# A three-stage transformer block: engine loops written out with constant semaphore counts

## The edit

`tile_steps` calls the same step function for every tile with a Python integer; the attention loops of all engines become Python loops. Every count is then an integer, `compute_val` and the waits on `consts_ready` that stood with it go, in all places as in the first two hunks here. The loops inside the branch of the running maximum stay.

```diff
         def heads_in(eng, t, p, b):
 
-            count = eng.compute_val((b + 1) * (128 * SETS))
-            eng.wait_ge(consts_ready, 1)
+            count = (b + 1) * (128 * SETS)
             eng.wait_ge(o_out, count)
...
-        def tile_steps(eng, step):
+        def tile_steps(step):
 
 
             def peeled(t):
                 step(t, t // 2, t % 2, lambda k: 0 <= t + k < TILES)
 
-            for t in range(-2, 2):
-                peeled(t)
-            with eng.Fori(0, (TILES - 4) // 2) as i:
-                step(i * 2 + 2, i + 1, 0, lambda k: True)
-                step(i * 2 + 3, i + 1, 1, lambda k: True)
-            for t in range(TILES - 2, TILES + 2):
+            for t in range(-2, TILES + 2):
                 peeled(t)
...
-            with sp.Fori(0, BATCH - 1) as b:
+            for b in range(BATCH - 1):
                 for s in range(SETS):
                     n = b * SETS + s
...
-            with pool.Fori(0, ROUNDS // 2 - 1) as i:
+            for i in range(ROUNDS // 2 - 1):
                 for u in range(2):
                     masks(i * (2 * ATT_TILES) + u * ATT_TILES, DIAGONAL)
...
-            with act.Fori(0, ROUNDS // 2) as i:
+            for i in range(ROUNDS // 2):
                 for u in range(2):
                     for k in range(ATT_TILES):
                         w = i * (2 * ATT_TILES) + (u * ATT_TILES + k)
...
             def add_attention(t, src):
...
-                count = dve.compute_val(t + 1)
-                dve.wait_ge(consts_ready, 1)
+                count = t + 1
                 dve.wait_ge(x2_ready, count)
...
-            with pe.Fori(0, ROUNDS // 2 - 1) as i:
+            for i in range(ROUNDS // 2 - 1):
                 for u in range(2):
                     round_of(i * (2 * ATT_TILES) + u * ATT_TILES, i * 2 + u, u, True, i)
```

More of the change, by code:

```diff
@@ L278, in heads_in @@
         def heads_in(eng, t, p, b):
-            count = eng.compute_val((b + 1) * (128 * SETS))
-            eng.wait_ge(consts_ready, 1)
+            count = (b + 1) * (128 * SETS)
             eng.wait_ge(o_out, count)
             if counted(t):
-                count = eng.compute_val(t)
-                eng.wait_ge(consts_ready, 1)
+                count = t
                 eng.wait_ge(o_norm, count)
@@ L334, in gates_out @@
             def gates_out(S, t, p, reused):
-                count = sp.compute_val(t + 1)
-                sp.wait_ge(consts_ready, 1)
+                count = t + 1
                 sp.wait_ge(S.gT, count)
@@ L396, in step_a @@
                     gates_out(A, t + 1, 1 - p, there(-1))
-            tile_steps(sp, step_a)
+            tile_steps(step_a)
             sp.wait_ge(flag_ready, 1)
@@ L426, in round_in @@
             def round_in(b, s, n):
-                count = sp.compute_val((n + 1) * ATT_TILES)
-                sp.wait_ge(consts_ready, 1)
+                count = (n + 1) * ATT_TILES
                 sp.wait_ge(s_ready, count)
                 stack_in(b, s, s % 2, att_in[s % 2])
-                count = sp.compute_val(round_done(n))
-                sp.wait_ge(consts_ready, 1)
+                count = round_done(n)
                 sp.wait_ge(probs_free, count)
@@ L436, in sums_out @@
             def sums_out(b, s, n):
-                count = sp.compute_val(2 * n + 4)
-                sp.wait_ge(consts_ready, 1)
+                count = 2 * n + 4
                 sp.wait_ge(o_copied, count)
@@ L443, in inverses_out @@
             def inverses_out(b, s, n):
-                count = sp.compute_val(n + 1)
-                sp.wait_ge(consts_ready, 1)
+                count = n + 1
                 sp.wait_ge(l_inv, count)
@@ L485, in _ @@
             sums_out(BATCH - 1, SETS - 1, ROUNDS - 1)
-            tile_steps(sp, step_c)
+            tile_steps(step_c)
             sp.wait_ge(stored, 16 * TILES)
@@ L551, in deviation @@
             def deviation(done, normed, v, r, t):
-                count = pool.compute_val(t * 5 + 3)
-                pool.wait_ge(consts_ready, 1)
+                count = t * 5 + 3
                 pool.wait_ge(done, count)
@@ L570, in gated @@
             def gated(S, t, p, c):
-                count = pool.compute_val(t * CHUNKS + (c + 1))
-                pool.wait_ge(consts_ready, 1)
+                count = t * CHUNKS + (c + 1)
                 pool.wait_ge(S.h, count)
@@ L581, in low @@
             def low(S, t, p):
-                count = pool.compute_val(t + 1)
-                pool.wait_ge(consts_ready, 1)
+                count = t + 1
                 pool.wait_ge(S.hi, count)
@@ L598, in rotate @@
             def rotate(t, kind):
-                count = pool.compute_val(t * 2 + kind + 1)
-                pool.wait_ge(consts_ready, 1)
+                count = t * 2 + kind + 1
                 pool.wait_ge(part, count)
@@ L651, in heads @@
             def heads(t):
-                count = pool.compute_val((t + 1) * 32)
-                pool.wait_ge(consts_ready, 1)
+                count = (t + 1) * 32
                 pool.wait_ge(o_in, count)
@@ L671, in step_c @@
                     front_dev(C, t + 2)
-            tile_steps(pool, step_a)
+            tile_steps(step_a)
             def mask(base, c, u):
                 k, starts = 2 * c + u, DIAGONAL[c]
-                count = pool.compute_val(base + (k + RING + 1))
-                pool.wait_ge(consts_ready, 1)
+                count = base + (k + RING + 1)
                 pool.wait_ge(exp_done, count)
@@ L709, in _ @@
             heads(1)
-            tile_steps(pool, step_c)
+            tile_steps(step_c)
         @block.scalar
@@ L846, in _ @@
             act.wait_ge(x0_in, 16)
-            tile_steps(act, step_a)
+            tile_steps(step_a)
             act.wait_ge(flag_ready, 1)
@@ L886, in step_c @@
                     gates_T(C, t + 1)
-            tile_steps(act, step_c)
+            tile_steps(step_c)
         @block.vector
@@ L909, in moments @@
                 ins.then_inc(done, 1)
-                count = dve.compute_val(t * 5 + 1)
-                dve.wait_ge(consts_ready, 1)
+                count = t * 5 + 1
                 dve.wait_ge(done, count)
@@ L937, in top_two @@
                                   rb[:, :].unsqueeze(1).to_broadcast([P, SUB, EXPERTS]), ALU.add).then_inc(S.top, 1)
-                count = dve.compute_val(t * TOP + 1)
-                dve.wait_ge(consts_ready, 1)
+                count = t * TOP + 1
                 dve.wait_ge(S.top, count)
@@ L1158, in _ @@
             dve.wait_ge(x0_in, 16)
-            tile_steps(dve, step_a)
+            tile_steps(step_a)
             dve.wait_ge(magnitudes, TILES)
@@ L1204, in positive @@
                 dve.wait_ge(l_step, n + 1)
-            with dve.Fori(0, ROUNDS // 2 - 1) as i:
+            for i in range(ROUNDS // 2 - 1):
                 for u in range(2):
@@ L1265, in _ @@
             front_moments(C, 1)
-            tile_steps(dve, step_c)
+            tile_steps(step_c)
         @block.tensor
@@ L1409, in _ @@
             pe.wait_ge(small_in, 48)
-            tile_steps(pe, step_a)
+            tile_steps(step_a)
             pe.wait_ge(guard_step, 2)
@@ L1538, in step_c @@
                     gates_trans(C, t + 1)
-            tile_steps(pe, step_c)
+            tile_steps(step_c)
 _INS = ["L0_attn_x", "L0_attn_w_qkv", "L0_attn_w_o", "L0_attn_log_scale", "L0_ffn_router_w", "L0_ffn_router_b",
```

## The program it belongs to

```python
x = x + 0.5 * ffn(layernorm(x))      # top 2 of 8 routed experts + 2 shared, hidden 64
x = x + attn(layernorm(x))           # 16 heads of 8, rotary, causal softmax, w_o
x = x + 0.5 * ffn(layernorm(x))

def expert(xf, w1, w3, w2):
    return silu(xf @ w1) * (xf @ w3) @ w2
def ffn(x):
    gates = softmax(top-2 of x @ router_w + router_b)   # other logits are -inf
    return sum_e gates[e] * expert_e(x) + sum_s expert_s(x)
def attn(x):
    q, k, v = heads(x @ w_qkv); q, k = rotate(q), rotate(k)
    s = q @ k.T / sqrt(8), causal
    return (softmax(s) @ v) @ w_o
```

## The kernel as it stood

| | before |
|---|---|
| time, median of 3 | 647.77 us (646.72 to 650.13) |
| profiled execution, own time | 646.78 us |
| its span | 645.0 us |
| instructions | 13098 |
| PE busy | 544.8 us, 84% |
| VectorE busy | 437.9 us, 68% |
| ScalarE busy | 402.7 us, 62% |
| GpSimd busy | 287.6 us, 45% |
| instruction queues q8, q14 | 15 and 21 packets, 0.25 and 0.16 MB |

### Its profile

One profiled execution on the slowest core, in us unless ns is written; L12 is line 12 of the kernel. 1 busy time (PEld: TensorE's weight loads), 2 busy tenths in 40 slices (PEclk: granted clock), 3 DMA queues, 4 the chain that ended last, 5 costly groups with the idle time before them and its releaser, 6 DMA issues. The chain is left out here.

```text
span 645.0 us, 13098 instructions
## 1 busy us (share of the span) xinstructions
PE 544.8 (84%) x3890; PEld 333.1 (52%) x3890; DVE 437.9 (68%) x933; ACT 402.7 (62%) x602; POOL 287.6 (45%) x403
## 2 busy tenths in 40 slices
PE   3567786976977489999999999999999598788886
PEld 2456665865866333333333333333334477666776
DVE  5849999889887505555555555555556989888874
ACT  3327254335413389999999999999997333332231
POOL 6135567647637233333333333333334345445533
PEclk9978999988989669999999999999999989999999
DMA  8931456455465933333333333333322344342323
GB/s 222 266 74 42 100 177 186 112 180 170 128 195 174 366 116 107 114 114 114 114 114 114 114 114 114 114 114 114 115 51 50 99 116 124 100 108 89 74 74 84
DMA packets 50676, 81.64 MB, mean 127 GB/s; under 512 B 7505, under 2 KB 22225, under 8 KB 50641
## 3 DMA queue, kind: packets, MB, share of 16 engines
q1 hardware_dynamic: 48912, 78.09, 41.5%
q10 hardware_dynamic: 1728, 3.15, 1.5%
HBM read 49.50 MB, written 31.72 MB: 126 GB/s over the span
## 5 line engine op out<-in xcount | busy, mean ns | idle before, releaser
L864 ACT ACTIVATE pr<-ps 128x1024 f32<-128x1024 f32 x288 | 264.3, 1532 | 3.2 <-PE ps L1453 3.2
L691 POOL TENSOR_SCALAR_AFFINE_SELECT pr<-pr 128x256 f32<-128x256 f32 (+1 forms) x224 | 98.4, 456 | 160.3 <-ACT pr L864 156.3
L1472 PE MATMUL ps<-pr,vv 128*32 128x512 f32 (+3 forms) x1536 | 154.5, 498 | 1.1 <-POOL pr L691 1.1
L1453 PE MATMUL ps<-qst,kst 32*128 32x512 f32 (+2 forms) x768 | 131.2, 428 | 4.5 <-issue 2.4
L1453 PEld LDWEIGHTS ps<-qst,kst 32*128 32x128 f32 x768 | 64.2, 186 | 121.8 <-ACT pr L864 99.8
L762 ACT ACTIVATE tu<-ps 128x512 f32<-128x512 f32 x80 | 47.5, 594 | 105.8 <-PE ps L1280 104.4
L579 POOL TENSOR_TENSOR pr<-pr 128x512 f32<-128x512 f32 x64 | 81.7, 1287 | 45.0 <-DMA pr<-g_d 23.4
L1327 PE MATMUL ps<-w,pr 128*128 128x128 f32 x640 | 85.2, 282 | 19.5 <-POOL pr L579 19.3
L1198 DVE RECIPROCAL half<-half 128x1024 f32<-128x1024 f32 x15 | 98.3, 6553 | 0.5
L1327 PEld LDWEIGHTS ps<-w,pr 128*128 128x128 f32 x640 | 81.9, 197 | 26.3 <-POOL pr L579 16.6
L979 DVE SCALAR_TENSOR_TENSOR tu<-tu,ps 128x512 f32<-128x512 f32 x80 | 54.3, 679 | 28.5 <-ACT tu L762 28.3
(11 more groups left out here) (133 smaller groups left out, 696.5 us busy)
## 6 DMA issues: line engine op xcount, KB each, us to landing
pr<-g_d SPq DMA_DIRECT2D x32, 512.0 KB, 6.5
v_d<-vst SPq DMA_DIRECT2D x32, 256.0 KB, 2.3
qst<-qs_d SPq DMA_DIRECT2D x16, 512.0 KB, 3.5
kst<-ks_d SPq DMA_DIRECT2D x16, 512.0 KB, 4.3
vv<-v_d SPq DMA_DIRECT2D x16, 512.0 KB, 3.3
qs_d<-rh SPq DMA_DIRECT2D x16, 256.0 KB, 2.9
ks_d<-rh SPq DMA_DIRECT2D x16, 256.0 KB, 3.0
qs_d<-mrow SPq DMA_DIRECT2D x4, 512.0 KB, 6.2
```

Of the source, the lines that this page charges most:

```text
L691: ins = pool.affine_select(out=blocks, in_=blocks, compare_op=ALU.is_ge, fill=0.0, base=0, pattern=[[0, blocks.shape[1]], [1, P]], channel ...
L864: act.activation(pr[:, k % PROBS, :], psS[k % RING], ACT.Exp, scale=SCALE).then_inc(exp_done, 1)
L1453: ins = pe.matmul(psS[k % RING][:, h * TILE + at:h * TILE + at + n], kst[rows, p, kb * P:(kb + 1) * P], qst[rows, p, q:q + n], start=True, ...
L1472: ins = pe.matmul(psO[32 * g:32 * g + 32, h, q - h * TILE:q - h * TILE + w], vv[:, p, kb, g, :], pr[:, (2 * c + g // 2) % PROBS, x:x + w], ...
```

## On the chip

Change in run time: -0.62%.

| | before | after |
|---|---|---|
| time, median of 7 | 649.74 us (646.72 to 651.28) | 645.03 us (644.38 to 647.36) |
| ratio | | 0.9938, 95% interval 0.9914 to 0.9962 |
| profiled execution, own time | 646.78 us | 645.03 us |
| its span | 645.0 us | 643.3 us |
| its mean granted clock | 0.960 | 0.939 |

The change makes the kernel faster by 0.62%, which is 4.0 us of 649.74; the medians are 4.7 us apart. The profiled execution of before, 646.78 us, is as fast as the fastest of its seven timed ones, so the two traces are only 1.7 us apart. A gain of 6.4 us was forecast, and 4.0 us is what the ratio gives. The forecast started from 647.77 us, the median of the first three runs; from there to 645.03 us it is 2.7 us.

What follows compares the result with a forecast made beforehand. ScalarE's exponentials were taken to bound attention, and a ring of hand-overs with VectorE closest to full the expert stages. Eight looped steps at 0.8 us give 6.4 us, from 647.77 to 641.4 us, range 635 to 647.5.

Steps and rivals of the forecast that it cites:

- Attention gives nothing: Attention's eight unrolled round pairs: ScalarE's exponentials set the pace, register work and back edges are hidden, so no gain.
- The register work in front of waits: Expert stages, `hidden` in a looped step: 0.09 us for each of five chunks, 0.45 us.
- 0.8 us of each looped step in both expert stages: Four looped steps in each expert stage: `hidden` plus moments, top-two and gates, partly hidden; 8 times 0.8 is 6.4 us.
- somewhat more: First expert stage: a gain above 0.8 us per looped step, with less in the second; no separate size given.
- 18.93 busy microseconds of 22: First expert stage's step: VectorE is closest to full in the ring of hand-overs, 18.93 of 22 us busy.
- The way to the other side: Late fetches or VectorE beside GpSimd: 1.5 us at eight iterations, 12 us back, about 653 us; slower by over 0.5%: 0.11.

## Afterwards

### Why the prediction named the right direction and too large a gain

The result first: written out with constant counts, the kernel takes 645.03 us instead of 649.74, ratio 0.9938, or 4.0 us. The main cause is the second expert stage written out with constants. With that stage alone written out the kernel took 645.37 us against 649.77 beside it, ratio 0.9933; with the first stage alone written out 648.62 us, ratio 0.9983 with an interval that includes 1. Inside that stage the traces point to the run-time counts, and the whole times do not confirm it; more on this at the end.

- **Attention gives nothing.** Right. ScalarE's exponentials followed each other at 0.917 us before and after, with no gap at a loop's edge, and a program twice as long to fetch (31 packets on the instruction queue where there were 15) left no hole at a pair of rounds.
- **The register work in front of waits costs VectorE 0.09 us in `hidden` (two dependent instructions for each of a step's five chunks of hidden units), 0.45 us a step.** The cost is right, the number of places is not. In a looped step the second half came 0.80 us behind the first; with constants it comes 0.70 us behind; with register counts put back by another way and no back edge it is 0.81 us. But only three of the five chunks of a looped step show it. The other two stood at 0.71 to 0.73 us before the change already, and VectorE's queue ran 24 register operations between the halves for 40 looped chunks. So this term is 0.27 us.
- **0.8 us of each looped step in both expert stages, 6.4 us in all.** This is the step that failed, in its size and above all for the first stage. In the second stage a step gained 0.5 us: its four middle steps took 72.38 us before and 70.35 after. The whole second stage was 2.6 us shorter on the average of the profiled kernels, 111.29 against 113.86 us (one kernel, told of at the end, stands outside both averages). The rest of the 4.0 us was found in no one place. In the first stage, where "somewhat more" was expected because VectorE looked fuller, nothing shows: 152.64, 153.74 and 155.85 us in three profiles with its loops, 155.76 and 153.03 us in two without. In the two profiles of before and after its four middle steps even grew, from 91.74 to 96.52 us.
- **The whole.** That 645.03 us lies inside the range, 635 to 647.5 us, owes something to luck: 0.8 us was too much for a step of the second stage, the first stage gave nothing that shows, part of the gain has no place in the sum, and the sum started from 647.77 us, where the seven runs have 649.74.
- **Why the first stage gave nothing that shows.** The forecast read 18.93 busy microseconds of 22 as VectorE's own work. Part of it was waiting for GpSimd: two comparisons of 128x32 were booked with 2.44 us while GpSimd ran instructions of 1.29 us back to back, and with 0.29 us in steps where it didn't. With GpSimd's products and low parts in this stage cut from 512 to 64 columns, VectorE's busy time in the stage fell from 134.19 to 108.50 us and the stage from 152.64 to 122.79 us, and constant counts were then worth 0.56 us a step. With GpSimd's work whole and TensorE's clock held up, they were worth 0.19 us, and the part of the step from the residual to the gates stayed at 13.4 us with and without them. Against this stands that from the first to the eighth residual the stage gained about as much in both pairs, 2.0 us with the clock held and 1.8 us with GpSimd cut. So GpSimd's hold is shown, and that it alone took the gain is not. The Trainium skill (SBUF — State Buffer, "SBUF: two separate sides") says that GpSimd and certain VectorE instructions, among them those with two SBUF inputs against a GpSimd instruction that reads SBUF, lock one pair of ports for a whole instruction, and that the other engine is fully blocked. By that rule, the trace agrees: the comparison has two SBUF inputs and GpSimd's products read SBUF, while `hidden`, with one input in PSUM, kept its 0.68 us beside the same GpSimd products.
- **What was not in the forecast at all: TensorE's clock.** In the first stage TensorE waits 3.2 us of a step for the gates, before the change and after it, and its granted clock falls to 0.50, the 1.2 GHz level, by the matmuls behind the wait. In the two profiles this lasts 3.3 us in most middle steps before and 6.8 us after. That is no effect of the change: with the second stage alone written out the first stage's loops are as they were, and a step has 6.8 us of low clock and takes 24.62 us; with the first stage alone written out it has 3.3 us and takes 23.95 us. With nine matmuls that compute nothing put around this wait the clock stayed at 1.00, and the kernel took 644.28 us with loops and 640.66 us written out. The part of a step behind the gates fell from 10.32 to 9.24 us and from 10.70 to 8.99 us. So the low clock costs 1.1 to 1.7 us of a step, more than constant counts could save in it. With the clock held the whole first stage gained 2.0 us, 149.45 to 147.44 us. That suggests that the falling clock covers this gain, and does not show it: the two kernels with the nine matmuls are 3.6 us apart, no more than the two without them, and the second has three runs. The Trainium skill (TensorE: Matmul & The Clock Gate, "Part 1: The HAM clock gate") says that the array gets all pulses of its 2.4 GHz clock or half of them, by how busy it has lately been. By that rule, the trace agrees, 0.23 against 0.42 us from one matmul to the next.
- **The way to the other side, late fetches of program or short instructions beside GpSimd's.** The fetches didn't show. The collisions were there before the change and after it, VectorE's busy time in the first stage being 134.19 and 135.81 us, and never made the kernel slower than before.

What is open: how much of the second stage's gain is register work and how much the loop's own form. Putting register counts back without a back edge, for all engines but GpSimd, returned 1.3 of 1.8 us in the four middle steps (71.71 us against 70.00 to 70.84 with constants and 72.03 to 72.38 in loops) and 1.9 of 2.6 us in the stage, 113.16 against 111.29 us, and the gap in `hidden` with it. That speaks for the counts. But that kernel's median was 644.9 us, no slower than with constants. Its first stage took 155.85 us in the profile, though the same program took 152.64 us in the kernel before, and shifts of that size cover 1.9 us. Also open is why the kernel with one pass of four steps in each stage, whose counts the compiler made constants too, took 650.74 us, no less than before. Its four middle steps of the second stage were as short as with constants, 70.06 us. Its profile shows 2.3 us of the loss in the last interval at a clock of 0.86, and no run held that clock up.

### What to carry to other kernels

Taking sequencer work out pays at the dependent instructions of an engine that nothing else holds; count it from a gap between two such instructions, in every place and stage by stage, and expect a fraction where another engine holds the step. An engine's busy share can be another engine's hold: compare one short instruction's duration where its neighbour is idle with that where it isn't. And when a pipeline has a wait of TensorE in every step, look at the granted clock behind it before a forecast adds up small savings, and in more than one profile of the same program before its length is put down to a change.

### What the runs showed of the hardware

- The same 128x32 comparison pair of VectorE took 0.29 us alone and up to 2.44 us beside GpSimd's 128x512 products of 1.29 us. Cutting those products and differences to 64 columns in the first stage took 32 us off the kernel (648.76 to 616.61 us); GpSimd's busy time in the stage fell from 90.77 to 41.69 us and VectorE's from 134.19 to 108.50 us.
- Matmuls without use made the kernel faster: nine of 128x256 in each step of the first stage took the looped kernel from 650.09 to 644.28 us. Six of them, with gaps of 0.61 and 1.10 us left, did not hold the clock.
- One and the same program of the first stage took between 152.64 and 155.85 us in three profiles, in the order of its mean granted clock, 0.94, 0.90, 0.88. The low stretch of a step is 3.3 us in one profile and 6.8 us in another of one program.
- The counts of a loop that runs once were turned into constants by the compiler, so such a loop doesn't keep register work in a kernel.
